# Moving four transposes per chunk within TensorE's order in a state-space mixer

**Trace summary.** One profiled execution on the slowest core, in us unless ns is written; L12 is line 12 of the kernel. 1 busy time (PEld: TensorE's weight loads), 2 busy tenths in 40 slices (PEclk: granted clock), 3 DMA queues, 4 the chain that ended last, 5 costly groups with the idle time before them and its releaser, 6 DMA issues. The chain is left out here.

```text
span 1972.4 us, 30802 instructions
## 1 busy us (share of the span) xinstructions
PE 1850.1 (94%) x10342; PEld 1517.5 (77%) x10343; DVE 1095.4 (56%) x1887; ACT 833.6 (42%) x1534; POOL 573.9 (29%) x586
## 2 busy tenths in 40 slices
PE   4999999999999995399999999998999999999998
PEld 3777777777878773398989898887777777777776
DVE  5777777768677779733323333342644544544544
ACT  3656474655646564144443443442222222222222
POOL 1344351615242435433223323332601001001000
PEclk9999999999999997599999999999999999999999
DMA  6020101011120204333133323334333233233232
GB/s 215 22 86 11 74 11 74 21 64 41 44 76 9 85 0 151 110 108 129 64 123 113 113 80 124 113 108 149 107 107 119 72 106 118 73 106 118 73 106 96
DMA packets 87059, 173.63 MB, mean 88 GB/s; under 512 B 17153, under 2 KB 31489, under 8 KB 86785
## 3 DMA queue, kind: packets, MB, share of 16 engines
q1 hardware_dynamic: 67056, 136.08, 19.4%
q0 software_dynamic: 11360, 37.23, 6.0%
q10 hardware_dynamic: 8624, 0.10, 0.2%
HBM read 116.75 MB, written 56.62 MB: 88 GB/s over the span
## 5 line engine op out<-in xcount | busy, mean ns | idle before, releaser
L1197 PE MATMUL psG<-xsT_hi,we_hi 128*128 128x256 f32 (+1 forms) x888 | 249.7, 281 | 1.5 <-DVE xsT_lo L1299 1.5
L1197 PE MATMUL psG<-xsT_hi,we_lo 128*128 128x256 f32 (+1 forms) x888 | 249.1, 281 | 0.0
L1197 PE MATMUL psG<-xsT_lo,we_hi 128*128 128x256 f32 (+1 forms) x888 | 249.0, 280 | 0.0
L363 PE MATMUL psD<-xnT_hi,w_in_hi 128*128 128x512 f32 x576 | 229.6, 399 | 0.0
L363 PE MATMUL psD<-xnT_hi,w_in_lo 128*128 128x512 f32 x576 | 228.0, 396 | 0.0
L363 PE MATMUL psD<-xnT_lo,w_in_hi 128*128 128x512 f32 x576 | 227.9, 396 | 0.0
L1306 DVE TENSOR_TENSOR hid<-psG,gate 128x256 f32<-128x256 f32 (+1 forms) x111 | 46.2, 422 | 295.0 <-ACT gate L1254 294.9
L295 POOL TENSOR_TENSOR seg_rhs_hi<-upto,dA_hi 128x1024 fp32r<-128x1024 f32 x64 | 135.8, 2143 | 243.1 <-DVE dA_lo L710 243.1
L666 DVE SCALAR_TENSOR_TENSOR acc<-psD,cw,acc 128x511 f32<-128x511 f32 (+2 forms) x240 | 168.5, 744 | 32.5 <-ACT acc L531 28.9
L1197 PEld LDWEIGHTS psG<-xsT_hi,we_hi 128*128 128x128 f32 (+1 forms) x888 | 159.8, 180 | 3.5 <-issue 1.9
L1197 PEld LDWEIGHTS psG<-xsT_lo,we_hi 128*128 128x128 f32 (+1 forms) x888 | 160.2, 180 | 1.6
(11 more groups left out here) (240 smaller groups left out, 4173.2 us busy)
## 6 DMA issues: line engine op xcount, KB each, us to landing
expert_rows<-eo SPq DMA_DIRECT2D x74, 256.0 KB, 2.6
y_raw<-mixer_y SPq DMA_DIRECT2D x36, 512.0 KB, 3.5
mixer_y<-ybuf SPq DMA_DIRECT2D x32, 512.0 KB, 2.6
xrow<-_attn_hidden_states_dram SPq DMA_DIRECT2D x9, 1024.0 KB, 5.4
c_xnrow<-xn_rows SPq DMA_DIRECT2D x9, 1024.0 KB, 6.3
room<-_attn_hidden_states_dram SPq DMA_DIRECT2D x34, 256.0 KB, 2.6
xn_rows<-xrow SPq DMA_DIRECT2D x8, 1024.0 KB, 4.7
out_dram<-room SPq DMA_DIRECT2D x32, 256.0 KB, 2.0
```

The source lines that it names most:

```text
L363: ins = t.matmul(dst, w[s][:, k, j * P:(j + 1) * P], xnT[m][:, k, :], start=(n == 0), stop=(n == 3 * KH - 1))
L1197: ins = t.matmul(psG[0:rows, j, g, 0:PAIR], we[slot][a][:, c0:c0 + rows], xsT[c][:, k, :], start=(m == 0), stop=(m == 3 * KH - 1))
```

**Timings so far.**

| what | before |
| --- | --- |
| median of 3 runs | 1973.74 us (1973.01 to 1974.67) |
| profiled execution, time | 1974.38 us |
| profiled execution, span | 1972.4 us |
| TensorE busy | 1850.1 us (94%) |
| TensorE weight load busy | 1517.5 us (77%) |
| VectorE busy | 1095.4 us (56%) |
| ScalarE busy | 833.6 us (42%) |
| GpSimd busy | 573.9 us (29%) |
| granted TensorE clock, mean | 0.976 |

**Task.**

```python
Y_diag = einsum('bclhn,bcshn,bhcls,bcsh,bcshp->bclhp', Ch, Bh, Lmat, dtc, xc)
states = einsum('bclhn,bhcl,bclh,bclhp->bchpn', Bh, decay_states, dtc, xc)
...
Y_off = einsum('bclhn,bchpn,bhcl->bclhp', Ch, states_prev, state_decay_out)
Y = (Y_diag + Y_off).reshape(b, l, h, p) + x * Dskip[None, None, :, None]
```

**Change tried.** TensorE transposes the next batch's rows (`turn_next`) between the y products and the transposes that add `yoff`, in every chunk. Before, it did so behind the front of the next chunk, and in the last chunk ahead of the y products. The `uses` list follows the new order. In chunk 0, which has no `yoff`, y is signalled right behind its products.

```diff
--- before.py
+++ after.py
@@ -173,9 +173,9 @@
                 if c + 1 < C:
                     uses["D"].append(f"new{c}")
                 uses["D"].append(f"y{c}")
+                uses["S"].append(f"xn{c}")
                 if c + 1 < C:
                     front(c + 1)
-                uses["S"].append(f"xn{c}")
             rings = {"S": Ring(uses["S"], 2), "D": Ring(uses["D"], 3)}
             where = {n: (k, *v) for k, r in rings.items() for n, v in r.at.items()}
             if sum(len(r.at) for r in rings.values()) != len(where):
@@ -468,8 +468,6 @@
                                 ins = t.matmul(ps(f"new{c}")[:, q * 512:(q + 1) * 512], btok[:, :],
                                                xdec[:, q * 512:(q + 1) * 512], start=True, stop=True)
                             ins.then_inc(is_full(f"new{c}"), 1)
-                        else:
-                            turn_next(c)
 
                         wait_room(pe, b, f"y{c}")
                         wait_taken(pe, b, f"xt{c}")
@@ -481,17 +479,18 @@
                                 ins = t.matmul(ps(f"y{c}")[q * HD:(q + 1) * HD, j * P:(j + 1) * P],
                                                xdt[:, h * HD:(h + 1) * HD], decay[:, half, i, :],
                                                start=(j % 4 == 0), stop=(c == 0), skip_group_check=True)
+                        if not c:
+                            ins.then_inc(is_full(f"y{c}"), 1)
+                        turn_next(c)
                         if c:
                             wait_taken(pe, b, f"off{c}")
                             for j in range(XT):
                                 ins = t.matmul(ps(f"y{c}")[:, j * P:(j + 1) * P],
                                                yoff[:, j * P:(j + 1) * P], ident[:, :], is_transpose=True,
                                                start=False, stop=True, skip_group_check=True)
-                        ins.then_inc(is_full(f"y{c}"), 1)
+                            ins.then_inc(is_full(f"y{c}"), 1)
                         if c + 1 < C:
                             front(c + 1)
-                        if c + 1 < C:
-                            turn_next(c)
 
             @block.scalar
             def _(act):
```

**Estimate beforehand.** In the chunk stage TensorE hardly waits, with VectorE and GpSimd just behind in a ring of buffers. Terms of 1.8 + 2.2 + 1.5 = 5.5 us a batch, 44 us in eight, taken as 41, gave 2015 us, range 2006 to 2023.

**After the run.** The edit cost 2.0% of the run time.

The change made the kernel slower: 2015.16 us median (2009.88 to 2016.90, 4 runs) against 1974.20 us (1973.01 to 1975.47, 4 runs), a ratio of 1.0203 with a 95% interval of 1.0183 to 1.0223, so 41 us. That it is slower is clear of the noise; whether by more than 2% the interval leaves open. The profiled execution took 2014.69 us, with a span of 2012.7 us (before: 1972.4 us).

What follows compares the result with a forecast made beforehand.

Steps and rivals of the forecast that it cites:

- No wait to fill: Behind the y products: add-transposes follow after the usual 0.1 to 0.2 us, so moved transposes fill no wait for yoff.
- The slot and who frees it: In psS slot 0: TensorE transposes xn(c) only once VectorE's memset, behind its gate, frees xn(c-1); adds begin 2.2 us later.
- Chunk 1: At VectorE's add of y (L781): it begins 1.75 us later and gates the next new product, costing 1.8 us.
- the hand-over between the engines: From VectorE's freeing memset to TensorE, and from TensorE's adds back to VectorE's L781: about 0.2 us each.
- Chunk 2: Before the last chunk, which hangs on the segment products, exponents and decay: the later adds cost 2.2 us.
- Chunk 3: At the next batch's first product: xn3 needs xn2's slot, a 2.25 us turn instead of 0.75, costing 1.5 us, all exposed.
- the ring's slack: In the ring of buffers between engines: some slack may absorb part, so 41 us is taken instead of 44.
- The other side: At the off product, delayed 0.45 us in three chunks: slots free in time would gain 11 us, 1963 us; faster 0.02.

**Why the prediction was right, and where it was not.**

**Main cause.** TensorE now transposes the next batch's rows into `xn` between the y products and the transposes that complete y, and at that moment the slot that it needs in the two-slot psS ring is still held by the `xn` of the chunk before. So it waits for VectorE to free that slot, and y waits with it. This happened 24 times, in chunks 1 to 3 of eight batches, 39.2 us together, and was not there before. It takes both the early place and the shared slot. Before the change xn0 to xn2 shared a slot too, but TensorE came for it 2.6 us after it was free. And with TensorE's order as changed but neighbouring `xn` in different slots, the kernel took 1977.7 us instead of 2015.2 us (2013.0 us when measured again): the wait for the slot makes 35 to 37 of the 41 us, and 3.9 us are left for the order by itself.

**No wait to fill.** The prediction said that the transposes moved ahead of the adds filled no gap, as the adds already followed the y products after 0.1 to 0.2 us. Right: with neighbouring `xn` in different slots, the new order gains nothing and costs 3.9 us.

**The slot and who frees it.** It said that VectorE frees the slot only after its state update, its gate (the product of y with silu(z)) and the split of xn. Right: when VectorE split and freed xn ahead of the gate, the 39.2 us of waits fell to 6.4 us and the kernel took 1989.4 us. Its reason for the sharing was only half right. It took the reordered list to be what puts the `xn` next to each other in a slot; that is so for xn3 alone. For xn1 and xn2 the new thing is that TensorE asks for the slot ahead of the adds, 1.4 to 1.6 us before it is free.

**Chunk 1: 1.8 us forecast, 1.45 us measured.** The mis-sized term is the hand-over between the engines. The sum has two of 0.2 us, one from the freeing memset to TensorE and one back to VectorE; in chunk 1 they took 0.06 us (681.02 to 681.08) and 0.04 us (682.61 to 682.65), 0.3 us less. The 0.2 us had been taken from VectorE's own gap behind the memset. In chunk 2 they took 0.05 us and 0.20 us.

**Chunk 2: 2.2 us forecast, 1.61 us measured, and some 0.25 us more that shows in chunk 3.** The forecast charged the last chunk with the whole 2.2 us by which the adds come later. They did begin 2.13 us later behind the start of the y products (4.03 against 1.90 us), and the segment products 2.07 us later. But ScalarE's exponents were only 1.88 us and VectorE's `decay` 1.86 us later: not all of the delay of the segment products reaches them.

**Chunk 3: 1.5 us forecast; the stretch was 1.62 us longer, that 0.25 us included, so 1.37 us by itself.** The turn from freeing xn2 to the next batch's first product took 2.25 us, as forecast; before the change it was 0.88 us, not 0.75. With the last chunk's part alone the kernel took 1984.7 us, 10.8 us more, so it was all exposed.

**The sum.** The terms came to 5.5 us a batch, 44 us, and 41 us was forecast, with the ring's slack as the reason for taking off 3. The waits cost 4.7 us a batch, 37 us; the new order in chunks 0 to 2 alone cost 26.5 us and in chunk 3 alone 10.8 us, which says the same. That the median came out at 41 us more owes something to stretches at half clock, 2.8 us in the profiled run, which the forecast had not in it at all. So the 2015 us was met with a sum 7 us above the 37 us of the waits, a discount of 3 us for another reason, and some 4 us that no term stood for. The mechanism and its size to within a fifth were right; that the number came out to the microsecond is luck.

**The other side.** The forecast's way to a gain was that the off product, which follows the segment products, would come 0.45 us sooner in three chunks if slots were free in time, 11 us in all. With the new order kept and neighbouring `xn` in different slots it did not come sooner at all: 6.73 us behind the start of the y products, and 6.56 us before the change. The transposes still stand ahead of it, now in front of the segment products, and delay these as well. The kernel was 3.9 us slower. In chunks 1 and 2 nothing came of it (10.91 and 10.80 us from one add of y to the next, before 10.96 and 10.76 us), and in chunk 3 the later segment products delayed ScalarE's exponents by 0.6 us, of which 0.55 us reached the next batch. What an off product 0.45 us sooner would be worth is not shown.

**What to carry to other kernels.**

When buffers are handed out by position in a list, write down for each use which slot it gets, who frees that slot and when, and when its writer will ask for it, before and after. A shared slot costs nothing while the writer comes late: here TensorE came 2.6 us after the slot was free, and waited 1.4 to 1.9 us in each of three chunks once it came early. Moving a use can also rename the slots of others, as it did for xn3. A use placed right in front of critical work should take a slot whose last reader finished long ago; here other slots for three uses (xn1, cb2, xn3) won back 35 to 37 of the 41 us. And work for a later batch should be moved only into a real wait: where the trace shows 0.1 us between two instructions, there is nothing to fill.

**What the runs showed of the hardware.**

- VectorE's gate, a product of two tensors in SBUF, took 1.22 us alone. Where it began during a GpSimd instruction that reads SBUF too, 0.3 to 0.6 us behind that one's start, it took 2.40 to 2.64 us, while the GpSimd instruction kept its 1.90 us (the pair 3.75 us). In the kernel after the gate began 0.2 to 0.4 us before the end of the first GpSimd instruction of the pair and took 1.27 to 1.51 us; the second, which began behind the gate, took 2.88 us instead of 1.90 (the pair 4.73 us). So of two that overlap, the one that begins first goes on and the other stands. The Trainium skill says the same in "SBUF — State Buffer", section "Who interferes with whom": a VectorE instruction with two SBUF inputs contends with a GpSimd instruction that reads SBUF, and the issue order decides which of them blocks. The traces agree, in both orders.
- TensorE was granted half of its clock (1.2 of 2.4 GHz; 0.57 in the 7 us from 607 on, products every 0.43 us and not every 0.23) around one of the seven batch starts in each of the two profiles of the change. Ahead of it TensorE had been busy 4.69 us of the 7 us from 600 on, with waits of 1.90 us and 0.54 us (0.50 us in the second profile). The other six in each profile had waits of 1.90 us and 0.67 us and kept the full clock; one of them had 4.57 us of work in its last 7 us. In the one trace each of the kernel before and of the four varied kernels the granted clock from 100 to 700 us is 1.00. Why one start of seven is hit isn't shown.
- From the end of VectorE's memset to the start of the TensorE instruction that waited for it took 0.05 to 0.06 us (693.24 to 693.29, 703.46 to 703.52). VectorE's own next instruction came 0.17 us behind the memset where it was the add of y in chunk 2 (661.43 to 661.60), and 0.01 us where it was the next split (669.79 to 669.80), so that gap is no measure of a hand-over to another engine.
